# A bias spread through DRAM or by VectorE, and the output in three transfers or four

## The chip, the cores and the metric

The kernel runs on the eight cores of one Trainium2 chip, each with its own TensorE (matmuls), VectorE, ScalarE, GpSimd and SyncE (which issues DMAs). Every core works on 16 of the 128 samples. The metric is the device time of the slowest core, in microseconds, as the median of several runs.

## What is computed

x is (128 samples, 32 positions, 256 features), float32. Four residual layers follow each other; the weights of a sample are chosen by an index of its own.

```python
# layer 0: a gated MLP with low-rank adapters (i0 = itok_B_0_7)
gate = lora(x, Wg, Ag[i0], Bg[i0]); up = lora(x, Wu, Au[i0], Bu[i0])
x = x + lora(silu(gate) * up, Wd, Ad[i0], Bd[i0])
# layer 1 and 2: positions are mixed within a sample
x = x + einsum('bct,bcd->bdt', x, weights1[i0]) + bias[i0][:, :, None]
x = x + einsum('bct,bcd->bdt', x, weights2[i1])
# layer 3: a linear layer with a low-rank adapter
x = x + x @ W.T + scaling[i2] * ((x @ A[i2].T) @ Bm[i2].T)
```

Layers 1 and 2 mix positions and layer 3 mixes features, so the kernel joins layers 1 and 2 to one mixing matrix of 32x32 for each sample, M = (1 + W1)(1 + W2), and applies it after layer 3's linear part. The bias of layer 1 then goes through layer 2 and 3: for each token it is a scalar c (bias times the columns of W2, plus itself), and its part of the output is c times a row r of 256 values, where r depends on the adapter of layer 3.

## The kernel before

Each core has 512 tokens (16 samples of 32 positions), held as 2 blocks of 128 features by 512 tokens; the output has 4 groups of 128 tokens (4 samples each) by 256 features. float32 accuracy is kept by splitting each operand into a high and a low part (`_h`, `_l`): the high part is a copy to fp32r by ScalarE, the low part the difference by VectorE, and three matmuls take the place of one (`three`, lines 372 to 375). The order of every engine is written out by hand, and semaphores join them.

The stages, in TensorE's order (lines 511 to 554): the first factors and the gate and up matmuls for 8 chunks of 128 inner features (`base`, `second_factors`), with `down_first` (p_da) two chunks behind; the mixing matrices (`mix_matrices`); the down projection (`down`, `down_second`), which gives x1 in two halves of features; then layer 3 on x1: `last_first` (p_a3) and `last_base` (p_v) for the four groups, `last_second`, `bias`, and `mix`, whose results p_y are copied to yo and sent out.

VectorE's list (lines 637 to 723) is: splits of the first loads; then for each chunk c the product sg (L675), the split of a later weight piece (L617, `WITHIN`) and h_l (L679), with single steps put in at certain chunks: the transpose of the gathered W1 at c = 4 (L657), the sum c_tok at c = 5 (L660), the low part of r_st at c = 6 (L672), the diagonal blocks on_diag at c = 7 (L666). After the chunks: the mixing matrices prod and mt (L682 to L692), dam and da_l (L695, L698) between `down_first` and `down_second`, x1 (L630) and its low part x_l (L634), m3, v_l, and the copy of group 2 of the output (L723). ScalarE copies the other three groups (L606).

GpSimd prepares what depends on the indices. It gathers rows of three tables, four gathers each (L304): layer 1's weights with the bias (mix1), layer 2's weights transposed (mix2, for the bias) and as they are (mix3, for the mixing). Then come constants (L309 to L324), work on layer 3's weights (L330 to L335), the terms of c (`bias_p`, L340) and the split parts w1_r, w2_r (L346 to L353). Last is the spreading of c. VectorE's c_tok holds c by token along the partitions, one column for a group; the matmul wants it as rows over the tokens, in the places of each sample's adapter. GpSimd writes c_tok to DRAM (L357), waits for it and for the splits up to "rs", reads it back as one row into 96 partitions (L360), and masks and splits it to c_st:

```python
pool.dma_start(c_dram.rearrange("g p -> p g"), c_tok[:])                    # L357
pool.dma_start(c_row[:], c_dram.rearrange("(o g) p -> o (g p)", o=1)
                              .to_broadcast([BR, TOK]))                     # L360
c_hot = c_row * hot_s;  c_st = [high, low, high] of c_hot                   # L362 to L367
```

`bias` (L467) waits for s_cst, which the last of these raises. SyncE issues all large loads at the start and then the output (L259 to L265): group 0, group 1, and groups 2 and 3 together, each after the copies that it needs.

Of the kernel before, what the change touches and what calls it, by code (L numbers as in the profile page):

```python
# [55 lines left out]
OUT = ((0, 1), (1, 2), (2, 4))  # L56

# [4 lines left out]
def build(nc, x_fm, idx, w_a, w_c, w_d, w_3, w_1, w_2t, w_2, scal, c_dram, out):  # L62
    from contextlib import ExitStack
    ctx = ExitStack()
    with ctx:
# [26 lines left out]
        c_row = sb("c_row", [BR, TOK])  # L92
# [57 lines left out]
        hot_s = sb("hot_s", [BR, SPC])  # L150
        c_hot = sb("c_hot", [BR, TOK])
# [18 lines left out]
        d_cw, d_cr = sem("d_cw"), sem("d_cr")  # L170
# [5 lines left out]
        d_w2t = [sem(f"d_w2t{g}") for g in range(GROUPS)]  # L176
# [20 lines left out]
        s_zero, s_w1t, s_diag, s_prod, s_prodsum, s_prodr, s_mt = (  # L197
            sem(n) for n in ("s_zero", "s_w1t", "s_diag", "s_prod", "s_prodsum", "s_prodr", "s_mt"))
# [46 lines left out]
        def _(sp):  # L245
# [13 lines left out]
            for a, b in OUT:  # L259

                sp.wait_ge(s_yo, b - (b > BY_DVE))
                if b > BY_DVE:
                    sp.wait_ge(s_yo_dve, 1)
                sp.dma_start(out[a * P:b * P, :].rearrange("(g p) f -> p g f", p=P), yo[:, a:b]).then_inc(d_out, 16)
            sp.wait_ge(d_out, 16 * len(OUT))  # L265

        @block.gpsimd
        def _(pool):
# [33 lines left out]
            for k, mixed, table, landed in ((0, mix1, w_1, d_w1), (1, mix2, w_2t, d_w2t), (1, mix3, w_2_rows, d_w2)):  # L302
# [41 lines left out]
            for g in range(GROUPS):  # L344
                pool.wait_ge(d_w2[g], 16)
            const(nc.gpsimd.tensor_tensor(both[:, 1], mix3[:], one, ALU.add))  # L346
            pool.wait_ge(s_w1t, 1)
# [432 lines left out]
```

## Time and profile before

| | us |
|---|---|
| median of 3 runs | 75.61 (75.53 to 75.77) |
| the profiled execution | 75.64 |
| its span, slowest core | 73.9 (all cores 72.5 to 73.9) |
| TensorE busy on that core | 69.2 (94%) |
| VectorE, ScalarE, GpSimd busy | 42.1, 30.2, 34.9 |

The span goes from a core's first instruction to its last; some time lies outside it. Every row below is of this one execution. Starts are in microseconds from the start of the core's own span. A row of a timeline has the start, the length and, in brackets, how long the engine had been idle and what released it. Matmuls follow each other faster than one of them lasts, as they are pipelined, so the starts are what to read. Lines (L634) are those of the kernel before.

### The profile page before, as it was taken

What the parts mean: (1) busy time and instruction counts of PE and PEld (TensorE: products, weight loads), DVE (VectorE), ACT (ScalarE), POOL (GpSimd) and SP (SyncE); (2) the same over time, 40 slices, a digit from 0 to 9 for tenths busy, and PEclk for the clock granted to TensorE, in tenths of its full rate; (3) what the DMA queues carried; (4) which work ended last, traced back from release to release, by engine and by line L of the source; (5) the groups of instructions that cost most, each with busy time, mean ns of one, the idle gap of its engine ahead of it and who ended that gap; (6) DMA issues with size and microseconds to landing.
All of it is one profiled execution on the core that took longest, in us unless ns stands there. A gap on an engine that the chain in (4) does not pass through costs nothing.

```text
span 73.9 us, 956 instructions; the slowest of 8 cores (72.5 to 73.9 us)
## 1 busy us (share of the span) xinstructions
PE 69.2 (94%) x322; PEld 56.7 (77%) x322; DVE 42.1 (57%) x74; ACT 30.2 (41%) x53; POOL 34.9 (47%) x58
## 2 busy tenths in 40 slices
PE   5999999999999999999999999999999999699930
PEld 2358888888888888888888888888888888599920
DVE  0075689969829229149496198598033153964720
ACT  5236269298823523357642636310003030324730
POOL 3708788886877879899995000000003007700000
PEclk9999999888888888999999999999999999999999
DMA  0979999999998410000000002100000450000044
GB/s 1 229 198 251 212 292 314 309 282 344 303 314 298 180 44 0 0 0 4 0 0 1 0 0 9 9 0 0 0 0 0 29 78 0 0 0 0 0 142 142
DMA packets 3957, 7.36 MB, mean 100 GB/s; under 512 B 624, under 2 KB 2304, under 8 KB 3952
## 3 DMA queue, kind: packets, MB, share of 16 engines
q1 hardware_dynamic: 3408, 6.82, 29.1%
q0 software_dynamic: 544, 0.49, 6.1%
q14 instruction: 3, 0.02, 0.5%
q8 instruction: 2, 0.03, 0.4%
HBM read 6.78 MB, written 0.53 MB: 99 GB/s over the span
## 4 chain that ended last, share of the span: by engine, by line
PE 91%; DVE 3%; ACT 1%; issue 0%
PE p_down L375 6%; PE p_down L373 6%; PE p_down L374 6%; PE p_mix L508 5%; PE p_gate L416 5%; PE p_gate L417 5%; PE p_up L420 5%; PE p_gate L420 5%; PE p_up L417 4%; PE p_up L416 4%; PE p_down L380 4%; PE p_gate L373 3%; PE p_gate L374 3%; PE p_gate L375 3%; PE p_da L373 3%; PE p_da L375 3%
## 5 line engine op out<-in xcount | busy, mean ns | idle before, releaser
L675 DVE TENSOR_TENSOR sg<-sg,p_up 128x512 f32<-128x512 f32 x8 | 5.5, 687 | 12.0 <-PE p_up L375 12.0
L304 POOL DMA_INDIRECT mix<-w,rows x8 | 9.4, 1176 | 2.4 <-issue 2.1
L617 DVE TENSOR_TENSOR c_l<-raw_c,c_h 128x896 fp32r<-128x896 f32 (+3 forms) x11 | 9.1, 840 | 1.7 <-ACT c_h L563 1.7
L563 ACT CAST c_h<-raw_c 128x896 fp32r<-128x896 f32 (+3 forms) x11 | 8.0, 733 | 3.6 <-DMA raw_c<-w_c 3.6
L360 POOL DMA_DIRECT2D c_row<-c_dram x1 | 0.6, 587 | 16.7 <-DMA c_dram<-c_tok 16.7
L586 ACT ACTIVATE sg<-p_gate 128x512 f32<-128x512 f32 x8 | 4.8, 598 | 8.2 <-PE p_gate L375 6.4
L590 ACT CAST h_h<-sg 128x512 fp32r<-128x512 f32 x8 | 5.0, 621 | 7.7 <-DVE sg L675 5.7
L373 PE MATMUL p_down<-h_h,d_h 128*128 128x512 f32 x16 | 6.2, 390 | 0.0
L375 PE MATMUL p_down<-h_l,d_h 128*128 128x512 f32 x16 | 6.2, 390 | 0.0
L374 PE MATMUL p_down<-h_h,d_l 128*128 128x512 f32 x16 | 6.2, 389 | 0.0
L679 DVE TENSOR_TENSOR h_l<-sg,h_h 128x512 fp32r<-128x512 f32 x8 | 5.7, 716 | 0.0
L416 PE MATMUL p_gate<-x_h,c_h 128*128 128x512 f32 x14 | 5.7, 408 | 0.0
L417 PE MATMUL p_gate<-x_l,c_h 128*128 128x512 f32 x14 | 5.7, 406 | 0.0
L417 PE MATMUL p_up<-x_l,c_h 128*128 128x512 f32 x14 | 5.6, 402 | 0.0
L416 PE MATMUL p_up<-x_h,c_h 128*128 128x512 f32 x14 | 5.6, 402 | 0.0
L508 PE MATMUL p_mix<-const-bfloat16-1.0 128*128 128x512 bf16 x9 | 4.0, 626 | 0.9 <-PEq L773 0.9
L304 POOL DMA_INDIRECT mix<-w_2t,rows x4 | 4.2, 1048 | 1.2 <-issue 1.2
L420 PE MATMUL p_up<-x_h,c_l 128*128 128x512 f32 x14 | 4.5, 403 | 0.0
L420 PE MATMUL p_gate<-x_h,c_l 128*128 128x512 f32 x14 | 4.5, 402 | 0.0
L567 ACT CAST x_h<-x 128x256 fp32r<-128x256 f32 (+1 forms) x3 | 1.4, 478 | 6.0 <-DVE x L630 6.0
L592 ACT CAST da_h<-dam 128x512 fp32r<-128x512 f32 x1 | 0.6, 621 | 7.1 <-DVE dam L695 7.1
L375 PEld LDWEIGHTS p_down<-h_l,d_h 128*128 128x128 f32 x16 | 3.0, 188 | 0.7
(222 smaller groups left out, 178.9 us busy)
## 6 DMA issues: line engine op xcount, KB each, us to landing
raw_c<-w_c SPq DMA_DIRECT2D x6, 448.0 KB
raw_d<-w_d SPq DMA_DIRECT2D x2, 576.0 KB
raw<-w SPq DMA_DIRECT2D x1, 640.0 KB
raw_x<-x_fm SPq DMA_DIRECT2D x2, 256.0 KB, 3.6
raw_c<-w_c SPq DMA_DIRECT2D x2, 192.0 KB, 6.3
raw_a<-w_a SPq DMA_DIRECT2D x2, 128.0 KB, 3.4
raw_c<-w_c SPq DMA_DIRECT2D x2, 128.0 KB, 4.6
raw_c<-w_c SPq DMA_DIRECT2D x1, 256.0 KB, 5.7
```

Of the source, the lines that this page charges most:

```text
L304: nc.gpsimd.indirect_dma_start(out=mixed[:, g, :], out_offset=None, in_=table, in_offset=bass.IndirectOffsetOnAxis(ap=rows[:, k, g:g + 1], ...
L373: nc.tensor.matmul(psum, w_h, m_h, start=start, stop=False)
L374: nc.tensor.matmul(psum, w_l, m_h, start=False, stop=False)
L375: return nc.tensor.matmul(psum, w_h, m_l, start=False, stop=stop)
L416: nc.tensor.matmul(psum[:], c_h[:, c, q[k]], x_h[:, k], start=k == 0, stop=False)
L417: nc.tensor.matmul(psum[:], c_h[:, c, q[k]], x_l[:, k], start=False, stop=False)
L420: nc.tensor.matmul(psum[:], c_l[:, c, q[k]], x_h[:, k], start=False, stop=False)
L508: nc.tensor.matmul(p_mix[:], ones[:, 0:P], ones, start=True, stop=True)
L563: nc.scalar.copy(hi, raw).then_inc(s_hi, 1)
L617: nc.vector.tensor_tensor(lo, raw, hi.bitcast(F32), ALU.subtract).then_inc(s_lo, 1)
L675: nc.vector.tensor_tensor(sg[:, c % 2], sg[:, c % 2], p_up[c % 2][:], ALU.mult).then_inc(s_h, 1)
L679: nc.vector.tensor_tensor(h_l[:, c], sg[:, c % 2], h_h[:, c].bitcast(F32), ALU.subtract).then_inc(s_hlo, 1)
```

## The change

The bias: the transposed W2 is no longer gathered (eight gathers are left, mix1 and mix2, where mix2 is what mix3 was). VectorE transposes it in blocks of 32x32 beside W1, at c = 4, now after both gathers have landed; GpSimd's bias_p waits for both transposes. At c = 6 VectorE transposes c_tok, repeated 32 times, which puts a group's 32 values of each quarter along the free axis on all 32 partitions (c_rows). After mt and ahead of dam it multiplies each quarter with the mask of the adapters (four operations on 32 partitions, hot_s now on all 128 partitions), copies the result into two of c_st's three blocks and subtracts for the third. c_dram, its two transfers and GpSimd's last three operations go.

The output: SyncE sends groups 0, 1 and 2 one by one, group 2 after VectorE's copy; ScalarE itself sends group 3 after its last copy.

```diff
-OUT = ((0, 1), (1, 2), (2, 4))
-            for a, b in OUT:
-                sp.wait_ge(s_yo, b - (b > BY_DVE))
-                if b > BY_DVE:
+            for g in range(GROUPS - 1):
+                if g == BY_DVE:
                     sp.wait_ge(s_yo_dve, 1)
-                sp.dma_start(out[a * P:b * P, :].rearrange("(g p) f -> p g f", p=P), yo[:, a:b]).then_inc(d_out, 16)
-            sp.wait_ge(d_out, 16 * len(OUT))
+                else:
+                    sp.wait_ge(s_yo, g + 1)
+                sp.dma_start(out[g * P:(g + 1) * P, :], yo[:, g]).then_inc(d_out, 16)
+            sp.wait_ge(d_out, 16 * GROUPS)
...
-            for k, mixed, table, landed in ((0, mix1, w_1, d_w1), (1, mix2, w_2t, d_w2t), (1, mix3, w_2_rows, d_w2)):
+            for k, mixed, table, landed in ((0, mix1, w_1, d_w1), (1, mix2, w_2_rows, d_w2)):
...
-            const(nc.gpsimd.tensor_scalar(hot_s[:], idx_f[0:BR, SPC:2 * SPC], q_iota[0:BR], None, ALU.is_equal))
+            nc.gpsimd.tensor_scalar(hot_s[:], idx_f[:, SPC:2 * SPC], q_iota[:], None, ALU.is_equal).then_inc(s_hot, 1)
...
-            for g in range(GROUPS):
-                pool.wait_ge(d_w1[g], 16)
-                pool.wait_ge(d_w2t[g], 16)
-            nc.gpsimd.tensor_tensor(bias_p[:, :, 0:POS], mix2[:], mix1[:, :, POS + 1:], ALU.mult).then_inc(s_bp, 1)
+            pool.wait_ge(s_wt, 2)
+            nc.gpsimd.tensor_tensor(bias_p[:, :, 0:POS], w2_t[:], mix1[:, :, POS + 1:], ALU.mult).then_inc(s_bp, 1)
...
-            pool.wait_ge(s_c, 1)
-                pool.dma_start(c_dram.rearrange("g p -> p g"), c_tok[:]).then_inc(d_cw, 16)
-            pool.wait_ge(d_cw, 16)
-            pool.wait_ge(s_lo, n_split("rs"))
-            pool.dma_start(c_row[:], c_dram.rearrange("(o g) p -> o (g p)", o=1).to_broadcast([BR, TOK])).then_inc(d_cr, 16)
-            pool.wait_ge(d_cr, 16)
-            const(nc.gpsimd.tensor_tensor(c_hot[:].rearrange("p (s t) -> p s t", t=POS),
-                                          c_row[:].rearrange("p (s t) -> p s t", t=POS),
-                                          hot_s[:].unsqueeze(2).to_broadcast([BR, SPC, POS]), ALU.mult))
-            const(nc.gpsimd.tensor_copy(c_st[:], c_hot[:]))
-            low = slice(POS, 2 * POS)
-            nc.gpsimd.tensor_tensor(c_st[low], c_hot[low], c_st[low].bitcast(F32), ALU.subtract).then_inc(s_cst, 1)
-            pool.wait_ge(s_cst, 1)
...
+            act.wait_ge(s_yo, GROUPS - 1)
+            act.dma_start(out[(GROUPS - 1) * P:, :], yo[:, GROUPS - 1]).then_inc(d_out, 16)
...
                         dve.wait_ge(d_w1[g], 16)
-                    nc.vector.transpose(w1_t[:], mix1[:, :, 0:POS]).then_inc(s_w1t, 1)
+                        dve.wait_ge(d_w2[g], 16)
+                    nc.vector.transpose(w1_t[:], mix1[:, :, 0:POS]).then_inc(s_wt, 1)
+                    nc.vector.transpose(w2_t[:], mix2[:]).then_inc(s_wt, 1)
...
                 if c == CH - 2:
+                    dve.wait_ge(s_c, 1)
+                    nc.vector.transpose(c_rows[:], c_tok[:].unsqueeze(2).to_broadcast([P, GROUPS, POS])).then_inc(s_crow, 1)
...
+            dve.wait_ge(s_crow, 1)
+            dve.wait_ge(s_hot, 1)
+            for j in range(SPG):
+                q = slice(POS * j, POS * (j + 1))
+                own = hot_s[q].rearrange("a (g j) -> a g j", j=SPG)[:, :, j].unsqueeze(2).to_broadcast([POS, GROUPS, POS])
+                nc.vector.tensor_tensor(c_hot[:, :, j], c_rows[q], own, ALU.mult).then_inc(s_chot, 1)
+            dve.wait_ge(s_chot, SPG)
+            c_whole = c_hot[:].rearrange("a g j t -> a (g j t)")
+            for i in (0, 2):
+                nc.vector.tensor_copy(c_st[i * POS:(i + 1) * POS], c_whole).then_inc(s_chi, 1)
+            dve.wait_ge(s_chi, 2)
+            nc.vector.tensor_tensor(c_st[POS:2 * POS], c_whole, c_st[0:POS].bitcast(F32), ALU.subtract).then_inc(s_cst, 1)
             dve.wait_ge(s_da, 1)
```

VectorE's order behind the chunks, before (prod is the product of the mixing matrices, mt its blocks on the diagonal, dam the masked p_da):

```order
L687 TENSOR_TENSOR prod_r<-prod,prod_r 128x128 [waits s_prodr]
L692 COPY mt<-prod_r 32x8x32 [waits s_zero,s_prodr]
L692 COPY mt<-prod_r 32x8x32 x3
L695 TENSOR_TENSOR dam<-p_da,mask 128x512 [waits s_da]
L698 TENSOR_TENSOR da_l<-dam,da_h 128x512 [waits s_dahi]
```

and now:

```order
L669 TENSOR_TENSOR prod_r<-prod,prod_r 128x128 [waits s_prodr]
L674 COPY mt<-prod_r 32x8x32 [waits s_zero,s_prodr]
L674 COPY mt<-prod_r 32x8x32 x3
L681 TENSOR_TENSOR c_hot<-c_rows,hot_s 32x4x32 [waits s_hot,s_crow]
L681 TENSOR_TENSOR c_hot<-c_rows,hot_s 32x4x32 x3
L685 CAST c_st<-c_hot 32x512 [waits s_chot]
L685 CAST c_st<-c_hot 32x512
L687 TENSOR_TENSOR c_st<-c_hot,c_st 32x512 [waits s_chi]
L689 TENSOR_TENSOR dam<-p_da,mask 128x512 [waits s_da]
L692 TENSOR_TENSOR da_l<-dam,da_h 128x512 [waits s_dahi]
```

Seven operations stand between mt and dam now, ahead of the wait for p_da.

GpSimd's end, before (both and w_r are the parts of the mixing matrices, c_row, c_hot and c_st the spread bias):

```order
L353 TENSOR_TENSOR w_r<-both,w_r 128x4x32
L357 DMA c_dram<-c_tok 128x4x1 [waits s_c]
L360 DMA c_row<-c_dram 96x512 [waits s_lo,d_cw]
L362 TENSOR_TENSOR c_hot<-c_row,hot_s 96x512 [waits d_cr]
L365 CAST c_st<-c_hot 96x512 [waits s_pool]
L367 TENSOR_TENSOR c_st<-c_hot,c_st 32x512 [waits s_pool]
L65 UNCONDITIONAL_BRANCH [waits s_cst]
```

and now, from bias_p on:

```order
L334 TENSOR_TENSOR bias_p<-w_t,mix 128x4x32 [waits s_wt]
L335 COPY bias_p<-mix 128x4
L338 TENSOR_TENSOR both<-mix,ident 128x128
L339 TENSOR_TENSOR both<-w_t,ident 128x128 [waits s_pool]
L340 CAST w_r<-both 128x128 [waits s_pool]
L341 CAST w_r<-both 128x4x32
L343 TENSOR_TENSOR w_r<-both,w_r 128x128 [waits s_both]
L344 TENSOR_TENSOR w_r<-both,w_r 128x4x32
L63 UNCONDITIONAL_BRANCH
```

GpSimd's program ends with the parts of the mixing matrices; nothing of it comes after c_tok.

## Rows read from the trace of the kernel before

**Rows 1.** Spans and mean granted TensorE clock of three cores.
```profile
core 0: 73.9 us, clock 0.962
...
core 2: 73.4 us, clock 0.961
...
core 4: 72.5 us, clock 1.000
```

**Rows 2.** Chain that ended last, core 0: start us, us, engine, tile, line.
```profile
63.10 1.55 DVE x_l L634
```

**Rows 3.** Timeline of TensorE, cores 0, 1, 2: start us, us, operation [idle before <-releaser].
```profile
62.01 0.28 PE L373 MATMUL p_gate<-x_h,l_h 128*128 128x256 f32 x1
...
64.69 0.39 PE L373 MATMUL p_gate<-x_h,l_h 128*128 128x256 f32 x1 [0.74 <-DVE x_l L634]
...
70.53 0.28 PE L375 MATMUL p_down<-v_l,mt 128*128 128x256 f32 x1
...
62.58 0.28 PE L373 MATMUL p_gate<-x_h,l_h 128*128 128x256 f32 x1
...
70.57 0.28 PE L375 MATMUL p_down<-v_l,mt 128*128 128x256 f32 x1
...
62.62 0.28 PE L373 MATMUL p_gate<-x_h,l_h 128*128 128x256 f32 x1
...
70.16 0.28 PE L375 MATMUL p_down<-v_l,mt 128*128 128x256 f32 x1
```

**Rows 4.** VectorE by form, core 3, then core 0: busy us, mean ns | idle.
```profile
L634 DVE TENSOR_TENSOR x_l<-x,x_h 128x256 fp32r<-128x256 f32 x2 | 0.8, 422 | 0.1
...
L687 DVE TENSOR_TENSOR prod_r<-prod,prod_r 128x128 fp32r<-128x128 f32 x1 | 0.3, 293 | 0.0
```

**Rows 5.** Timeline of GpSimd, core 0.
```profile
56.59 0.59 POOL L360 DMA_DIRECT2D c_row<-c_dram  x1 [16.70 <-DMA c_dram<-c_tok]
61.29 1.04 POOL L362 TENSOR_TENSOR c_hot<-c_row,hot_s 96x512 f32<-96x512 f32 x1 [4.11 <-DMA c_row<-c_dram]
...
63.09 1.27 POOL L367 TENSOR_TENSOR c_st<-c_hot,c_st 32x512 fp32r<-32x512 f32 x1
```

**Rows 6.** Timeline of ScalarE and VectorE, core 0; then DMA issues, KB, us to landing.
```profile
70.84 0.37 ACT L606 COPY yo<-p_down 128x256 f32<-128x256 f32 x1 [0.34 <-PE p_down L375]
...
70.49 0.42 DVE L723 COPY yo<-p_da 128x256 f32<-128x256 f32 x1 [0.71 <-PE p_da L375]
...
out<-yo SPq DMA_DIRECT2D x2, 128.0 KB, 1.8
out<-yo SPq DMA_DIRECT2D x1, 256.0 KB, 2.3
...
scal_p<-scal POOLq DMA_DIRECT2D x1, 0.5 KB, 3.8
```

**Rows 7.** Busy time and DMA in a stretch of the end, core 0; last number GB/s.
```profile
72.25:72.75 0.50, 0.00 (x0) 0.00 (x0) 0.00 (x0) 0.00 (x0) 0.00 (x0) 1.00 1.03 348
```

**Rows 8.** Timeline of VectorE, then of TensorE, core 0.
```profile
50.56 1.23 DVE L692 CAST mt<-prod_r 32x256 fp32r<-32x256 f32 x4
54.73 0.69 DVE L695 TENSOR_TENSOR dam<-p_da,mask 128x512 f32<-128x512 f32 x1 [2.94 <-PE p_da L375]
56.10 0.69 DVE L698 TENSOR_TENSOR da_l<-dam,da_h 128x512 fp32r<-128x512 f32 x1 [0.69 <-ACT da_h L592]
...
57.93 0.39 PE L373 MATMUL p_down<-da_h,d_h 128*128 128x512 f32 x1
```

**Rows 9.** Timeline of VectorE, core 0, chunk 4.
```profile
29.53 0.30 DVE L657 STREAM_TRANSPOSE w_t<-mix 128x128 f32<-128x128 f32 x1
32.29 0.69 DVE L675 TENSOR_TENSOR sg<-sg,p_up 128x512 f32<-128x512 f32 x1 [2.45 <-PE p_up L375]
```

**Rows 10.** The page, costliest groups: busy us, mean ns | idle before, releaser.
```profile
L304 POOL DMA_INDIRECT mix<-w_2t,rows x4 | 4.2, 1048 | 1.2 <-issue 1.2
```

**Rows 11.** Timeline of TensorE, core 4.
```profile
36.98 0.36 PE L458 MATMUL p_down<-rs_h,ones_r 128*96 128x256 f32 x1 [1.01 <-DVE rs_l L617]
```

More of the change, by code:

```diff
@@ L91, in build @@
             pass
-        c_row = sb("c_row", [BR, TOK])
+        c_hot = sb("c_hot", [POS, GROUPS, SPG, POS])
         with nc.sbuf_tensor("rs", [P, 2, D], F32) as rs:
@@ L138, in build @@
         mix2 = sb("mix2", [P, GROUPS, POS])
-        mix3 = sb("mix3", [P, GROUPS, POS])
         w1_t = sb("w1_t", [P, GROUPS, POS])
+        w2_t = sb("w2_t", [P, GROUPS, POS])
         both = sb("both", [P, 2, GROUPS, POS])
@@ L149, in build @@
         rs_h, rs_l = (sb(f"rs_{s}", [P, 2, D], F32R) for s in "hl")
-        hot_s = sb("hot_s", [BR, SPC])
-        c_hot = sb("c_hot", [BR, TOK])
+        hot_s = sb("hot_s", [P, SPC])
+        c_rows = sb("c_rows", [P, GROUPS, POS])
         r_st = sb("r_st", [BR, D], F32R)
@@ L169, in build @@
         d_a = [sem(f"d_a{k}") for k in range(KC)]
-        d_cw, d_cr = sem("d_cw"), sem("d_cr")
         d_c0k = [sem(f"d_c0k{k}") for k in range(KC)]
@@ L175, in build @@
         d_w1 = [sem(f"d_w1{g}") for g in range(GROUPS)]
-        d_w2t = [sem(f"d_w2t{g}") for g in range(GROUPS)]
         d_w2 = [sem(f"d_w2{g}") for g in range(GROUPS)]
@@ L195, in build @@
         s_w3i, s_rs, s_both, s_bp, s_cst = (sem(n) for n in ("s_w3i", "s_rs", "s_both", "s_bp", "s_cst"))
-        s_zero, s_w1t, s_diag, s_prod, s_prodsum, s_prodr, s_mt = (
-            sem(n) for n in ("s_zero", "s_w1t", "s_diag", "s_prod", "s_prodsum", "s_prodr", "s_mt"))
+        s_zero, s_wt, s_hot, s_crow, s_chot, s_chi, s_diag, s_prod, s_prodsum, s_prodr, s_mt = (
+            sem(n) for n in ("s_zero", "s_wt", "s_hot", "s_crow", "s_chot", "s_chi", "s_diag", "s_prod", "s_prodsum", "s_prodr", "s_mt"))
         def chunk(c, a, b):
@@ L335, in _ @@
             nc.gpsimd.tensor_scalar(rs[:, 1], raw_3[:, B3:B3 + D], a1[:], scal_p[:], ALU.mult, ALU.mult).then_inc(s_rs, 1)
-            for g in range(GROUPS):
-                pool.wait_ge(d_w1[g], 16)
-                pool.wait_ge(d_w2t[g], 16)
-            nc.gpsimd.tensor_tensor(bias_p[:, :, 0:POS], mix2[:], mix1[:, :, POS + 1:], ALU.mult).then_inc(s_bp, 1)
+            pool.wait_ge(s_wt, 2)
+            nc.gpsimd.tensor_tensor(bias_p[:, :, 0:POS], w2_t[:], mix1[:, :, POS + 1:], ALU.mult).then_inc(s_bp, 1)
             nc.gpsimd.tensor_copy(bias_p[:, :, POS], mix1[:, :, POS]).then_inc(s_bp, 1)
             one = ident32[:].unsqueeze(1).to_broadcast([P, GROUPS, POS])
[L344 to L347, printed above, removed]
+            const(nc.gpsimd.tensor_tensor(both[:, 1], mix2[:], one, ALU.add))
             const(nc.gpsimd.tensor_tensor(both[:, 0], w1_t[:], one, ALU.add))
```

1 line of the change is left out of this document (removed).

## The prediction

> **What bounds the kernel now.** I read the cores first, then the chain of work that ended last, then each engine's timeline. The eight cores do the same work and the time follows the slowest. In the profiled execution that is core 0 with 73.9 us; core 2 took 73.4 [rows 1]. This execution took 75.64 us, so 1.74 us lie outside the span, and it stands 0.03 us above the median of the runs, 75.61. I make the sum against 75.64.
>
> The chain is TensorE for 91% of the span, matmul behind matmul. On core 0 it has one break: VectorE's x_l at 63.10 takes 1.55 us [rows 2], and TensorE waits 0.74 us for it [rows 3]. That operation is a subtraction of 128x256, and on core 3 the two of this form take 422 ns each [rows 4]. What runs beside it on core 0 is GpSimd's last step of the bias chain: c_st starts at 63.09 and takes 1.27 us [rows 5]. On core 3 GpSimd was done before. The bias has nothing to do with x_l; its chain only ends there because of two transfers through DRAM: GpSimd waited 16.70 us for the write of c_tok and 4.11 us for reading it back [rows 5]. The bias itself is not late: c_st is ready at 64.36, and its first reader on TensorE comes over 4 us later.
>
> What the delay costs TensorE is seen from the first matmul on x1 to the last matmul. Core 0: 70.53 - 62.01 = 8.52 us; core 1: 70.57 - 62.58 = 7.99; core 2, which has no delay: 70.16 - 62.62 = 7.54 [rows 3]. So 0.98 us are lost on core 0, 0.45 on core 1, nothing on core 2.
>
> Behind the last matmul come 3.3 us in which TensorE does nothing. ScalarE's copy of the last tile ends at 71.21, SyncE issues 256 KB at once, and they land 2.3 us later; a transfer of 128 KB lands after 1.8 [rows 6]. The last bytes move at 348 GB/s [rows 7].
>
> **The change, part by part.**
>
> 1. GpSimd loses the DRAM round trip and its three last operations, 61.29 to 64.36 on core 0 [rows 5]. It then runs nothing beside x_l, which goes back to 0.42 us and ends at 63.52, before the matmuls in front of it are all issued; core 2 shows the stretch without a wait, so nothing else is late there. Every core then needs 7.54 us for it. Cores 0, 1 and 2 start their last matmul at 62.01, 62.58 and 62.62 plus 7.54: 69.55, 70.12 and 70.16. The slowest is now core 2, which gains nothing by this, so the span goes from core 0's 73.9 to core 2's 73.4: 0.5 us, about half of what core 0 gets back.
>
> 2. VectorE gets seven operations between mt and dam. In that gap it waits 2.94 us for TensorE's p_da [rows 8]. Four multiplications of 32x128: the nearest row is a subtraction of 128x128 at 293 ns [rows 4], so 1.17 us. Two casts of 32x512: the four casts of 32x256 take 1.23 us together [rows 8], 0.31 each, and a subtraction of 512 takes 0.69 [rows 8]; a cast of 256 is cheaper than the 0.42 of a subtraction of 256 [rows 4], so I stay nearer to the first with 0.45, and 0.90 for both. One subtraction of 32x512: 0.69, as da_l. Sum 2.76 us, which fits in 2.94. Bounds: with casts at 0.31 it is 2.5; with all seven at 0.69 it is 4.8, which is 1.9 too late for dam. da_l ends at 56.79 and TensorE wants it at 57.93 [rows 8], so 1.1 us of this would still be hidden and 0.8 would stop TensorE at down_second(0). I take the value in the middle of what the nearest rows say and count 0; were the cover used up, each further microsecond would be one of the whole time.
>
> 3. The transposes take 0.30 us each, as the one of before, which stands ahead of a wait of 2.45 us [rows 9]. The second, for W2, lies in the same wait, and that of c_tok stands two chunks later ahead of the same kind of wait for p_up. Bounds: 0 and, if these covers were gone, 0.6; I count 0. The first now also waits for the W2 gathers, but they are issued earlier than before, because the four gathers of the transposed table ahead of them are gone: 4.2 us and 1.2 of idle time [rows 10].
>
> 4. Four gathers fewer bring all of GpSimd's constants these 5.4 us forward. Core 0 never waited for them. Core 4 did, 1.01 us for rs_l [rows 11], but its span of 72.5 is not the slowest [rows 1]. I count 0.
>
> 5. Output: four transfers of 128 KB in place of two and one of 256. SyncE takes the third when VectorE's copy ends at 70.91, ScalarE the last when its own copy ends at 71.21 [rows 6]. If ScalarE's issue works as SyncE's does, the last lands after 1.8 us instead of 2.3, a gain of 0.5; by the bytes, 0.75 us of movement at 348 GB/s become 0.38 [rows 7], a gain of 0.38. On the other side the bound is a loss (below). I take 0.4, as the bytes are the surer reading.
> A rule of the Trainium skill weighs this lower. The page DMA: Bandwidth & Descriptors, section "Anatomy of one DMA", fits one DMA as about 2.0 us and the bytes at 436 GB/s. By this estimate half of 256 KB saves 0.30 us, and the sum would be 0.1 us higher. The trace has 1.8 us for a whole transfer of 128 KB, less than the 2.3 of the fit.
>
> Sum: 75.64 - 0.5 - 0.4 = **74.7 us**, 1.2% below the median.
>
> **The rivals.**
>
> - *The tail gives nothing* (0.13). The third and the fourth transfer start only 0.30 us apart [rows 6] and use the same DMA engines. If their packets mix so that both land late, or if ScalarE issues 0.4 us more slowly, only the first term stays: 75.1. Against it: each needs the engines for 0.38 us, so they overlap by 0.1 at most.
> - *The contention moves instead of going* (0.07). GpSimd's elementwise work comes 5 us earlier, beside VectorE's splits of the weights. VectorE idles about 2.5 us in a chunk there [rows 9], which speaks against it, but a late rs_l did cost core 4 its 1.01 us [rows 11]. If the slowest core got such a wait: 74.7 + 1.0 = 75.7, about as before.
> The Trainium skill, SBUF — State Buffer, section "Who interferes with whom", says that a VectorE instruction with two SBUF inputs and a GpSimd instruction that reads SBUF exclude each other. The delayed x_l agrees with it (1.55 us beside 1.27 of GpSimd), and by that rule the splits could be met by the same.
> - *ScalarE's queue starts cold* (0.08), the case of the other side. The kernel never issued from ScalarE before, and this one transfer ends the program. GpSimd's early transfer of 0.5 KB took 3.8 us to land [rows 6], 2.0 more than 128 KB on SyncE at the end. If ScalarE's takes 3.8: 75.64 - 0.5 + (3.8 - 2.3) = 76.6, slower by 1.0. It decides from 2.8 us on, where the loss eats the 0.5 of the first term. Against it: those 3.8 us belong to another queue and to the start, when all loads begin at once.
> - *VectorE's block overruns* (0.03): at the 4.8 us of the upper bound it costs 0.8, and the sum is 75.5, no change.
> - *The change is larger* (0.10). Cores 0 and 2 had a mean granted clock of 0.96 where core 4 had 1.00 and needed 72.5 us [rows 1]. If the slowest core of an execution lies half way between core 2 and core 4, it ends 0.5 us earlier: 74.2.
>
> **How the numbers follow.** The forecast has 0.59. The range goes from 74.1, the larger change with a tail gain of 0.5, to 75.3, the first term alone with 0.2 for a scatter as among the runs of before. It leaves out the cases of 75.5 and above, 0.18 together. A measurement of this kernel can tell about 0.3%, 0.23 us, from no change. Faster by more than that, below 75.38: forecast, larger change and nearly all of the first rival, 0.59 + 0.10 + 0.12 = 0.81. Within it: the overrun and most of the cases at 75.7 that scatter downwards, 0.08. Slower: the cold queue and the rest, 0.11.
>
> **What would show it.** Right: GpSimd's last instruction near 35 us; x_l of 128x256 at 0.42 us on all cores; 7.5 us from the first x1 matmul to the last matmul on all of them; the seven new operations ending before p_da; the span ending some 2.3 us behind the last copy instead of 2.7. Wrong: an x_l above 0.5 us, a TensorE wait for dam or da_l, or a ScalarE transfer that lands later than 2.2 us after its issue. The forecast as a whole fails if the slowest core is set by its wait for the first loads or by its clock, which nothing here touches.

## The result, and the profile after

The kernel after takes **74.78 us** (median of 4 runs, 74.30 to 76.16), the one before 75.69 (median of 4, 75.53 to 77.49). The ratio is 0.986, 95% interval 0.982 to 0.990: 1.4% faster. Predicted were 74.7 us in a range of 74.1 to 75.3. The total agrees, but single steps missed, in both directions. Medians count every run, while ratios and their intervals compare fast runs alone (without those in which one die had a lower granted clock than the other or the time lay over 1.5% above the fastest), so the two need not agree, and there is no ratio for the f kernels below, which had one die at 0.96 throughout.

The profiled execution took 74.30 us, its slowest core 72.2, so 2.1 us lie outside the span, where before 1.74 did. The cores first (compare [rows 1]):

```profile
core 0: 71.4 us, clock 1.000
core 1: 71.2 us, clock 0.992
core 2: 71.3 us, clock 0.995
...
core 4: 72.2 us, clock 1.000
```

Then TensorE on cores 0 and 4, as in [rows 3]: the first matmul on x1 and the start of the last one.

```profile
60.48 0.28 PE L349 MATMUL p_gate<-x_h,l_h 128*128 128x256 f32 x1
...
68.02 0.28 PE L351 MATMUL p_down<-v_l,mt 128*128 128x256 f32 x1
...
61.55 0.28 PE L349 MATMUL p_gate<-x_h,l_h 128*128 128x256 f32 x1
...
69.08 0.28 PE L351 MATMUL p_down<-v_l,mt 128*128 128x256 f32 x1
```

From one to the other it is 68.02 - 60.48 = 7.54 us on core 0 and 69.08 - 61.55 = 7.53 on core 4; all eight cores have 7.53 or 7.54. Before they ranged from 7.53 to 8.52, mean 7.93. That is what the first step promised.

The slowest cores of the two profiled executions add up like this, with the prediction's own core 2 between them (a tail is the time from the start of the last matmul to the end of the span):

| | start of x1 | stretch | tail | outside | sum |
|---|---|---|---|---|---|
| before, core 0 | 62.01 | 8.52 | 3.37 | 1.74 | 75.64 |
| predicted, core 2 | 62.62 | 7.54 | 2.84 | 1.74 | 74.74 |
| after, core 4 | 61.55 | 7.53 | 3.12 | 2.10 | 74.30 |

(2.84 is core 2's 73.4 - 70.16 less the 0.4 of the output.) The stretch came out to 0.01 us. Three terms did not: the start of x1 was 1.07 earlier, the tail 0.28 longer, and 0.36 us more lay outside the span. Core 4 is the slowest by a wait for the first loads, which the change leaves as they were (us in total, times, longest); core 1, without one, started x1 at 60.34.

```profile
PE p_down L356 <- ACT a_h L539: 1.3, 2, 1.1
```

That x1 started earlier on core 0, 60.48 instead of 62.01, has a plain cause in this pair of profiles: the clock. Busy time by stretch, core 0, before and then after (engines PE, PEld, DVE, ACT, POOL with instructions, granted clock, DMA share, GB/s):

```profile
12.00:24.00 12.00, 12.00 (x48) 9.97 (x47) 9.37 (x13) 7.36 (x12) 9.56 (x9) 0.84 0.99 310
24.00:36.00 12.00, 12.00 (x52) 9.95 (x51) 6.70 (x11) 5.91 (x9) 10.92 (x20) 0.93 0.10 35
...
12.00:24.00 12.00, 12.00 (x55) 9.94 (x54) 10.23 (x15) 7.72 (x13) 9.74 (x13) 1.00 0.99 303
24.00:36.00 12.00, 12.00 (x55) 9.91 (x54) 7.25 (x12) 6.15 (x9) 10.76 (x18) 1.00 0.11 41
```

TensorE was busy all the time in both, but was granted 0.84 and 0.93 of its full 2.4 GHz before and 1.00 after: 48 and 52 matmuls against 55 and 55. After, core 0 even stood 0.9 us for a first load (a_h), before it had no such wait, and still x1 came 1.53 us earlier. Before, core 4 had 1.00 too, and so had most cores in the executions of the e and g experiments below; their mean spans compare those. Whether the change has a part in the clock is open. In these a core had a mean clock between 0.95 and 0.99 in 24 of 368 cases for the kernel before (their mean span is 75.0 us) and in 3 of 96 for e4, but only in 6 of 472 for the kernels with the bias on VectorE. The mean spans leave these cores out, so a gain by them would come on top.

VectorE's block, core 0, as in [rows 8], and x_l:

```profile
49.04 1.24 DVE L674 CAST mt<-prod_r 32x256 fp32r<-32x256 f32 x4
50.31 1.22 DVE L681 TENSOR_TENSOR c_hot<-c_rows,hot_s 32x128 f32<-32x128 f32 x4
51.56 0.87 DVE L685 CAST c_st<-c_hot 32x512 fp32r<-32x512 f32 x2
52.46 0.68 DVE L687 TENSOR_TENSOR c_st<-c_hot,c_st 32x512 fp32r<-32x512 f32 x1
53.20 0.69 DVE L689 TENSOR_TENSOR dam<-p_da,mask 128x512 f32<-128x512 f32 x1
...
61.58 0.76 DVE L612 TENSOR_TENSOR x_l<-x,x_h 128x256 fp32r<-128x256 f32 x2
```

The four products take 1.22 us together, the two casts 0.87, the subtraction 0.68, with the gaps 2.83 from 50.31 to 53.14. dam follows after 0.06, no more late than before: from dam to the first matmul on x1 it was 62.01 - 54.73 = 7.28 us before and is 60.48 - 53.20 = 7.28 now. x_l's two halves take 0.76 together, at the undisturbed size on every core.

The end, core 0: SyncE's three issues, VectorE's copy, ScalarE's last copy and its issue, then the issues with KB and time to landing (compare [rows 6]).

```profile
67.66 1.32 SPq L260 DMA_DIRECT2D out<-yo  x3
...
67.98 0.42 DVE L717 COPY yo<-p_da 128x256 f32<-128x256 f32 x1 [0.71 <-PE p_da L351]
...
68.33 0.37 ACT L582 COPY yo<-p_down 128x256 f32<-128x256 f32 x1 [0.34 <-PE p_down L351]
68.73 0.37 ACTq L584 DMA_DIRECT2D out<-yo  x1
...
out<-yo SPq DMA_DIRECT2D x3, 128.0 KB, 2.0
...
out<-yo ACTq DMA_DIRECT2D x1, 128.0 KB, 2.3
```

And the bytes of the end, by windows (last number GB/s), as in [rows 7]:

```profile
69.20:69.70 0.50, 0.00 (x0) 0.00 (x0) 0.00 (x0) 0.00 (x0) 0.00 (x0) 1.00 0.79 262
69.70:70.20 0.50, 0.00 (x0) 0.00 (x0) 0.00 (x0) 0.00 (x0) 0.00 (x0) 1.00 1.03 338
70.20:70.70 0.50, 0.00 (x0) 0.00 (x0) 0.00 (x0) 0.00 (x0) 0.00 (x0) 1.00 0.18 60
```

Last, the DMA queues on the page (packets, MB, share of 16 engines):

```profile
q0 software_dynamic: 320, 0.22, 2.8%
q10 hardware_dynamic: 144, 0.13, 0.5%
...
q14 instruction: 2, 0.02, 0.1%
```

q0 carried 544 packets before and carries 320: the gathers and the two transfers that are gone. q14 carries instructions, 2 pieces within the span where before there were 3. That line turned out to matter.

### The profile page after: what moved, and what is told of

Read it like the earlier page. It is cut to its first block, busy times and chain, and to the rows that moved or that the text cites. A ratio compares the mean times of both kernels' runs of the same rounds, so it can differ in the third digit from the quotient of the medians.

```text
span 72.2 us, 950 instructions; the slowest of 8 cores (70.9 to 72.2 us)
## 1 busy us (share of the span) xinstructions
PE 67.2 (93%) x322; PEld 54.2 (75%) x322; DVE 43.7 (61%) x83; ACT 30.1 (42%) x53; POOL 24.4 (34%) x49
## 4 chain that ended last, share of the span: by engine, by line
PE 83%; DMA 9%; SPq 2%; ACT 2%; issue 0%
DMA raw_x<-x_fm 9%; PE p_down L351 6%; PE p_down L349 6%; PE p_down L350 6%; PE p_up L393 4%; PE p_gate L393 4%; PE p_gate L392 4%; PE p_up L396 4%; PE p_gate L396 4%; PE p_up L392 4%; PE p_gate L350 3%; PE p_gate L349 3%; PE p_gate L351 3%; PE p_da L349 3%; PE p_da L350 3%; PE p_da L351 3%
## 5 line engine op out<-in xcount | busy, mean ns | idle before, releaser
L300 POOL DMA_INDIRECT mix<-w,rows x8 | 8.6, 1074 | 2.4 <-issue 2.1
L592 DVE CAST x_h<-raw_x 128x256 fp32r<-128x256 f32 x2 | 0.6, 320 | 4.9 <-DMA raw_x<-x_fm 4.9
L350 PEld LDWEIGHTS p_down<-h_h,d_l 128*128 128x128 f32 x16 | 3.0, 188 | 0.6
```

What stands on the lines that cost most here:

```text
L300: nc.gpsimd.indirect_dma_start(out=mixed[:, g, :], out_offset=None, in_=table, in_offset=bass.IndirectOffsetOnAxis(ap=rows[:, k, g:g + 1], ...
L350: nc.tensor.matmul(psum, w_l, m_h, start=False, stop=False)
```

## The experiments

Each kernel was timed beside runs of the kernel before on the same chip. Runs of one chip share those (the e's, the f's, the g's). Since the slowest of eight cores scatters by more than a microsecond, two quantities tell more than the ratio: the **mean span** over all cores and executions, and the **time outside the span** (device time less the slowest core's span), which repeats closely. For the kernel before the latter is 1.74 or 1.75 in the median on every chip.

### The change again, and its two halves

e1_after is the changed kernel. e2_bias_only has the new bias and the old output; e4_output_only the reverse; e3_four_by_sync has the new bias and sends all four groups from SyncE.

```diff
 # e2_bias_only, against the kernel after
+OUT = ((0, 1), (1, 2), (2, 4))
+            for a, b in OUT:
+                sp.wait_ge(s_yo, b - (b > BY_DVE))
...
-            act.wait_ge(s_yo, GROUPS - 1)
-            act.dma_start(out[(GROUPS - 1) * P:, :], yo[:, GROUPS - 1]).then_inc(d_out, 16)
```

```diff
 # e3_four_by_sync, against the kernel after
-            for g in range(GROUPS - 1):
+            for g in range(GROUPS):
...
-                    sp.wait_ge(s_yo, g + 1)
+                    sp.wait_ge(s_yo, g + 1 - (g > BY_DVE))
...
-            act.dma_start(out[(GROUPS - 1) * P:, :], yo[:, GROUPS - 1]).then_inc(d_out, 16)
```

```diff
 # e4_output_only, against the kernel before
-            for a, b in OUT:
+            for g in range(GROUPS - 1):
...
+            act.wait_ge(s_yo, GROUPS - 1)
+            act.dma_start(out[(GROUPS - 1) * P:, :], yo[:, GROUPS - 1]).then_inc(d_out, 16)
```

Expected of e1_after:

> The changed kernel once more, as the measure for the three beside it. Every core needs 7.5 us from its first matmul on x1 to its last matmul, the time is 74.7 us, and the time outside the span is again near 2.1 us (74.30 - 72.2 in its first profile) where before it was 1.74. If those 2.1 us were an accident of one execution, this one shows anything from 1.7 to 2.1.

Expected of e2_bias_only:

> The bias spread by VectorE, the output in three transfers by SyncE as before. Theory A (ScalarE's transfer costs time outside the span, and inside it saves little): outside the span 1.7 us, 3.27 us from the last matmul to the end, 7.5 us for the stretch; the time is 0.2 us BELOW that of the changed kernel, about 74.5. Theory B (the terms of the prediction: 0.5 by the bias, 0.4 by the output): the time is 0.4 us above the changed kernel, 75.1. Theory C (the time outside the span belongs to the bias part): outside the span 2.1 here too.

Expected of e3_four_by_sync:

> The changed kernel with all four transfers issued by SyncE. The fourth is issued about 0.15 us later than by ScalarE, as SyncE is still busy with the third, and should land after 1.8 to 1.9 us. Theory A: outside the span 1.7 us, end of the span 3.05 to 3.2 us behind the last matmul, time 0.3 below the changed kernel, 74.4. Theory B (ScalarE's queue costs nothing of its own): 0.1 us above the changed kernel, 74.9.

Expected of e4_output_only:

> The kernel before with the new output alone (fourth transfer by ScalarE). Theory A: outside the span 2.1 us, x_l still delayed by 0.5 to 1.1 us on some cores, and the time 0.1 to 0.3 us above the kernel before. Theory B: 0.4 us below the kernel before, 75.2.

| | median us (runs) | ratio, 95% interval | mean span | outside |
|---|---|---|---|---|
| before | 76.10 (29) | | 72.97 +- 0.06 | 1.75 |
| e1_after | 75.39 (6) | 0.989 (0.975 to 1.002) | 71.82 +- 0.09 | 2.14 |
| e2_bias_only | 75.18 (12) | 0.997 (0.990 to 1.003) | 71.94 +- 0.06 | 2.11 |
| e3_four_by_sync | 75.50 (12) | 1.001 (0.994 to 1.008) | 71.90 +- 0.07 | 2.14 |
| e4_output_only | 75.72 (12) | 0.994 (0.988 to 1.001) | 72.81 +- 0.08 | 1.73 |

(Mean spans with their standard error, over cores whose granted clock was at least 0.99, some 40 to 220 of each.) The ratios of the halves are inconclusive: none of these four intervals leaves 1 out. The other columns are not. The bias part alone takes 1.03 +- 0.08 us off the span and adds 0.36 outside it; the output part takes 0.16 +- 0.10 off and adds nothing. So Theory A, that the ScalarE transfer brings the time outside the span, falls: e3 without that transfer has 2.14, e4 with it 1.73. The time belongs to the bias part, as Theory C said. The medians alone would have misled: e2's lies 0.2 below e1's, as Theory A had it, and e4's 0.4 below that of before, as Theory B had it.

The output half also shows what the DRAM round trip costs when it is later than in the first profile. e4_output_only: GpSimd on core 3 as in [rows 5], then TensorE's wait (us in total, times, longest) on core 3; then TensorE's wait on core 6 with VectorE's operation behind it, and TensorE's wait on core 7.

```profile
59.66 0.59 POOL L360 DMA_DIRECT2D c_row<-c_dram  x1 [18.23 <-DMA c_dram<-c_tok]
64.68 1.17 POOL L362 TENSOR_TENSOR c_hot<-c_row,hot_s 96x512 f32<-96x512 f32 x1 [4.44 <-DMA c_row<-c_dram]
...
66.67 1.26 POOL L367 TENSOR_TENSOR c_st<-c_hot,c_st 32x512 fp32r<-32x512 f32 x1
...
PE p_gate L467 <- POOL c_st L367: 0.8, 1, 0.8
...
PE p_gate L373 <- DVE x_l L636: 0.9, 1, 0.9
...
60.93 0.69 DVE L636 TENSOR_TENSOR x_l<-x,x_h 128x512 fp32r<-128x512 f32 x1 [0.69 <-ACT x_h L567]
...
PE p_up L417 <- issue: 1.5, 1, 1.5
```

On core 3 c_st was ready at 67.93, and TensorE stood 0.8 us for the bias itself; its stretch was 8.78, core 4's 9.02, the mean of the cores 8.25. From the end of the write's issue to the data read back it was 19.5 to 22.3 us on the cores of the first profile and 22.3 to 25.0 here: if the round trip ends 3 us later, its result is late and not only in the way. The waits on cores 6 and 7 are of other kinds. The x_l on core 6 is that of the first half (128x512), which took its undisturbed 0.69 us while GpSimd computed nothing; its sum x had started late, for a reason that the trace doesn't name. Core 7 stood 1.53 us at 25 us for nothing that the profile shows.

For the tail, e3_four_by_sync, core 1:

```profile
67.19 1.80 SPq L260 DMA_DIRECT2D out<-yo  x4
...
67.86 0.37 ACT L582 COPY yo<-p_down 128x256 f32<-128x256 f32 x1 [0.34 <-PE p_down L351]
```

Four issues of SyncE take 1.80 us, three took 1.32 in the kernel after: it needs about 0.45 for each, though the copies come 0.36 apart. Measured from the end of the last copy, mean of eight cores, in us:

| | last byte | end of the span |
|---|---|---|
| before | 1.83 | 2.60 |
| e2_bias_only, old output | 1.84 | 2.61 |
| e3_four_by_sync | 1.82 | 2.59 |
| e1_after | 1.70 | 2.50 |
| after, first profile | 1.71 | 2.51 |
| e4_output_only | 1.70 | 2.46 |

Splitting the last transfer gives next to nothing by itself (e3 against e2: 0.02); letting ScalarE issue it gives 0.11 (e1 against e3), and both together 0.13 (e4 against before). The Trainium skill, DMA: Bandwidth & Descriptors, section "Issuing engines are not separate DMA queues", says that transfers of several engines run on the same 16 DMA engines and that a second issuing engine saves only the sequencer's time. The runs agree, with 0.11 to 0.13 us.

### What adds 0.36 us outside the span

The first guess was that GpSimd now ends too early. f1_late_memset gives GpSimd a last word at the end; f3_round_trip_kept makes the two transfers again, to a tile that nobody reads, and f4_twelve_gathers gathers the transposed W2 again, likewise unread. f2_beside_x_low is another question: it puts GpSimd's last subtraction back beside x_l, into a spare tile, when all else is as after. What f2, f3 and f4 add is extra work, and none of the computation is left out.

```diff
 # f1_late_memset, at the end of GpSimd's program
+            pool.wait_ge(s_y, 1)
+            nc.gpsimd.memset(late[:], 0.0).then_inc(s_late, 1)
+            pool.wait_ge(s_late, 1)
```

```diff
 # f2_beside_x_low, at the end of GpSimd's program
+            pool.wait_ge(s_cst, 1)
+            pool.wait_ge(s_x1hi, 2)
+            nc.gpsimd.tensor_tensor(spare[:], c_hot[...], c_st[0:POS].bitcast(F32), ALU.subtract).then_inc(s_late, 1)
```

```diff
 # f3_round_trip_kept, at the end of GpSimd's program
+            pool.wait_ge(s_c, 1)
+            with nc.allow_non_contiguous_dma(reason="512 words, once"):
+                pool.dma_start(c_dram.rearrange("g p -> p g"), c_tok[:]).then_inc(d_cw, 16)
+            pool.wait_ge(d_cw, 16)
+            pool.wait_ge(s_lo, n_split("rs"))
+            pool.dma_start(c_row[:], c_dram[...].to_broadcast([BR, TOK])).then_inc(d_cr, 16)
+            pool.wait_ge(d_cr, 16)
```

```diff
 # f4_twelve_gathers
-            for k, mixed, table, landed in ((0, mix1, w_1, d_w1), (1, mix2, w_2_rows, d_w2)):
+            for k, mixed, table, landed in ((0, mix1, w_1, d_w1), (1, mix_t, w_2t, d_w2t), (1, mix2, w_2_rows, d_w2)):
...
+            for g in range(GROUPS):
+                pool.wait_ge(d_w2t[g], 16)
```

Expected of f1_late_memset:

> The changed kernel and one write of 128x1 by GpSimd that waits for the first result of the last matmuls. The second runs showed that the time outside the span is 2.1 us in every kernel with the bias on VectorE and 1.74 in every kernel with the DRAM round trip, whoever issues the output. Theory D (it grows because GpSimd is done at 35 us and idles to the end): here 1.75 us, and the time 0.3 us below the changed kernel. Theory E (it comes from what GpSimd no longer moves through DRAM, or from something else in the program): 2.1 us, the time as the changed kernel's.

Expected of f2_beside_x_low:

> The changed kernel and one subtraction of 32x512 by GpSimd that starts when the second high part of x1 is there, as VectorE's x_l does; its result goes nowhere. Theory (a two-input instruction of GpSimd beside it stretches x_l): x_l of 128x256 takes 1.0 to 1.6 us instead of 0.42 on all cores, TensorE waits 0.3 to 0.9 us for it, the stretch is 8.0 to 8.5 us instead of 7.53, and the spans are 0.5 to 1.0 us longer. Rival (x_l was long for another reason, such as DMA traffic of the round trip): 0.42 us and 7.53 us.

Expected of f3_round_trip_kept:

> The changed kernel that still writes c_tok to DRAM and reads it back into a tile nobody uses; the bias goes through VectorE. It tells the two halves of the chain apart. Theory (what cost time was GpSimd's arithmetic beside x_l and the lateness of c_st, not the transfers): stretch 7.53 us on all cores, spans as the changed kernel's, 71.7 on average over the cores. Rival (the transfers disturb the core): spans near 72.5. Time outside the span: 1.75 if it belongs to GpSimd's late work or to the transfers, 2.1 if it is neither.

Expected of f4_twelve_gathers:

> The changed kernel with the four gathers of the transposed table put back, into a tile nobody uses. Theory: GpSimd's constants come 5.4 us later and now and then a core waits for rs_l, but on average over the cores the span grows by 0.2 us at most (71.7 to 71.9). Rival (the gathers cost more, as they run beside the loads): 72.2 or more. Time outside the span 2.1 us under both.

| | median us (runs) | mean span | outside | moving piece of q14, all cores, us |
|---|---|---|---|---|
| before | 75.92 (7) | 73.13 +- 0.11 | 1.75 | 33 to 35 (first profile) |
| f1_late_memset | 76.05 (5) | 73.36 +- 0.12 | 1.74 | 0.6 to 0.8 behind the span |
| f2_beside_x_low | 76.50 (6) | 73.39 +- 0.13 | 1.89 | 65 to 68 |
| f3_round_trip_kept | 75.14 (6) | 72.59 +- 0.11 | 1.74 | 59 to 61 |
| f4_twelve_gathers | 75.75 (6) | 72.84 +- 0.13 | 1.70 | 28 to 32 |

(Mean spans over cores with a clock of at least 0.95; die 0 had 0.96, die 1 0.98 in all of them.) f1: outside came back to 1.74, but the span grew: its tail was 3.66 us where after has 3.20, so nothing was gained, where a gain of 0.3 us had been expected. f3: 1.74, with the stretch at 7.53 on all cores. f4: 2.1 had been expected and 1.70 came, with GpSimd done early. That is a miss: an early end of GpSimd is not the cause.

What the kernels with 2.1 outside have in common is in the queue of instructions. Each execution brings three pieces on q14. Each is 8 KB. Two come at 41 to 47 us in every kernel; the other one moves. Here it is for core 0, before and then after, each in a window that holds it alone (packets, MB, share of the DMA engines):

```profile
core 0 of [0, 1, 2, 3, 4, 5, 6, 7], span 73.9 us
...
q14 instruction: 1, 0.01, 1.9%
...
core 0 of [0, 1, 2, 3, 4, 5, 6, 7], span 71.4 us
...
q14 instruction: 1, 0.01, 6.6%
```

Before, it arrives between 33 and 34 us, in the middle of GpSimd's work. After, GpSimd's program is shorter, and the piece comes between 72.5 and 73.0, when the span of 71.4 is over. In after, e1, e2, e3, g1 and g4 (the g kernels follow below) it comes 1.5 to 1.85 us behind the end of the core's span, and the time outside is 2.08 to 2.14 in the median. In before, e4, f3 and f4 it comes within the span, and outside are 1.70 to 1.75. f2 has it within the span too, but 1.89 outside, which nothing here explains. The Trainium skill, DMA: Bandwidth & Descriptors, section "Queues, rings and completion order", counts row 14 of the queues as the runtime's own, for refills among other things. The name of the queue in these traces ("q14 instruction") agrees.

For the contention, f2_beside_x_low, core 1: GpSimd's spare subtraction, x_l, and TensorE's wait.

```profile
64.43 1.46 POOL L349 TENSOR_TENSOR spare<-c_hot,c_st 32x512 fp32r<-32x512 f32 x1 [29.98 <-ACT x_h L550]
...
64.32 1.86 DVE L619 TENSOR_TENSOR x_l<-x,x_h 128x256 fp32r<-128x256 f32 x2
...
PE p_down L356 <- DVE x_l L619: 0.3, 1, 0.3
```

The 0.76 us of the two halves become 1.86 as soon as GpSimd subtracts 32x512 beside them, the stretch is 8.13 on average of the cores instead of 7.53, and TensorE waits 0.3 for x_l on every core. Compared with f3 on the same chip the mean span is 0.80 +- 0.17 us longer. The Trainium skill, SBUF — State Buffer, section "Who interferes with whom", has it that a VectorE instruction with two SBUF inputs and a GpSimd instruction that reads SBUF exclude each other; 0.76 against 1.86 agrees. f3 is the counterpart: with the two transfers alone, without arithmetic, the stretch stays at 7.53 on every core. (The changed kernel itself did not run on that chip, so what the transfers cost elsewhere isn't measured.)

### Moving the piece, the output by two engines, and the block doubled

g2_padded adds eight writes of 128x1 to the end of GpSimd's program, near 35 us, where nobody waits. g3_padded_alternate also lets ScalarE issue group 1 behind its second copy and group 3 behind its last, with groups 0 and 2 left to SyncE. g4_block_twice runs VectorE's new block a second time, extra work that gives the same values, to see whether the 2.94 us of cover [rows 8] were real.

```diff
 # g2_padded, at the end of GpSimd's program
+            for _ in range(8):
+                const(nc.gpsimd.memset(pad[:], 0.0))
```

```diff
 # g3_padded_alternate, g2_padded and
-            for g in range(GROUPS - 1):
+            for g, s, n in ((0, s_yo, 1), (BY_DVE, s_yo_dve, 1)):
...
+                if g == 1:
+                    act.wait_ge(s_yo, 2)
+                    act.dma_start(out[P:2 * P, :], yo[:, 1]).then_inc(d_out, 16)
```

```diff
 # g4_block_twice: the block follows itself
+            dve.wait_ge(s_cst, 1)
+            for j in range(SPG):
...
+            nc.vector.tensor_tensor(c_st[POS:2 * POS], c_whole, c_st[0:POS].bitcast(F32), ALU.subtract).then_inc(s_cst, 1)
...
-            pe.wait_ge(s_cst, 1)
+            pe.wait_ge(s_cst, 2)
```

Expected of g1_after, the changed kernel again:

> The changed kernel as the measure for the three beside it on this chip: 2.1 us outside the span, one fetch of instructions of 8 KB about 1.5 us behind the span's end, 1.7 us from the last copy to the last byte of the output.

Expected of g2_padded:

> The changed kernel with eight writes of 128x1 at the end of GpSimd's program (at 35 us), each waited for. The traces show that the three kernels with 2.1 us outside the span fetch a piece of GpSimd's instructions 1.5 us behind the span's end, and that the others, whose GpSimd program is longer, have fetched it before (at 33 to 35 us in the kernel before, at 28 with twelve gathers, at 59 to 67 with late work). Theory (the time outside grew because that fetch fell to the end): the fetch comes before 45 us, 1.74 us outside the span, the time 0.35 us below the changed kernel's. Rival (the fetch is only a companion, or eight instructions are too few): 2.1 us and the same time as the changed kernel.

Expected of g3_padded_alternate:

> The padded kernel, with groups 1 and 3 sent by ScalarE and groups 0 and 2 by SyncE. In the changed kernel the third transfer starts only when SyncE is done with the second, and the fourth's bytes queue behind it: the last byte is written 1.69 us after the last copy where 0.93 us to the first byte and 0.38 us of bytes give 1.31. Theory: 1.35 to 1.5 us from the last copy to the last byte, less 0.07 because ScalarE's copy of group 3 starts later, so 0.15 to 0.3 us below the padded kernel. Rival (the DMA engines themselves set the pace, 512 KB in 1.9 us): still 1.65 to 1.7 us, no gain.

Expected of g4_block_twice:

> The changed kernel with VectorE's block of seven operations done twice, 2.8 us more ahead of dam. The block ends just as p_da is ready (dam starts 0.06 us behind it), and da_l had 1.1 us to spare. Theory: dam comes 2.8 us later, TensorE stops 1.6 to 1.7 us at down_second(0), the stretch from x1 on stays 7.5 us, and spans and time grow by 1.65 us. Rival (there is more cover than that, for instance because TensorE's later waits shrink): less than 1.0 us.

| | median us (runs) | ratio, 95% interval | mean span | outside |
|---|---|---|---|---|
| before | 77.00 (17) | | 73.14 +- 0.06 | 1.74 |
| g1_after | 75.08 (13) | 0.991 (0.986 to 0.996) | 71.78 +- 0.06 | 2.12 |
| g2_padded | 74.07 (6) | 0.978 (0.972 to 0.985) | 71.61 +- 0.08 | 1.77 |
| g3_padded_alternate | 74.66 (7) | 0.988 (0.981 to 0.995) | 71.72 +- 0.09 | 1.76 |
| g4_block_twice | 76.76 (3) | 1.017 (1.007 to 1.026) | 73.78 +- 0.13 | 2.12 |

(The mean spans are again of cores at a clock of at least 0.99.)

g2_padded's page, queue of instructions:

```profile
q14 instruction: 3, 0.02, 0.1%
```

All three pieces are inside the span again, the moving one at 26 to 29 us (28 on core 0), and the time outside is 1.77 instead of 2.12. Eight writes that nobody needs take 0.35 us off the kernel. **This version beats both kernels**, 2.2% below the one before by the ratio. Five of its six runs (73.89 to 74.20, and one of 75.50) lie below every run of the changed kernel on this chip (74.41 at the lowest). Its median is 1.0 below the changed kernel's; 0.35 of that is the time outside, 0.17 +- 0.10 the mean span, and the rest is scatter of the slowest core, of which 6 runs say little: g3, padded in the same way, has 74.66.

g3_padded_alternate, core 1, SyncE's issues and ScalarE's copies and issues:

```profile
67.97 1.11 SPq L258 DMA_DIRECT2D out<-yo  x2
...
67.93 0.37 ACT L582 COPY yo<-p_down 128x256 f32<-128x256 f32 x1
68.33 0.37 ACTq L585 DMA_DIRECT2D out<-yo  x1
68.75 0.37 ACT L582 COPY yo<-p_down 128x256 f32<-128x256 f32 x1 [0.45 <-PE p_down L351]
69.15 0.34 ACTq L587 DMA_DIRECT2D out<-yo  x1
```

SyncE has two issues instead of three, and none stands in another's way: the last byte comes 1.42 us behind the last copy and the end of the span 2.18, in place of 1.71 and 2.46 in g2. The tail is shorter by 0.29 as forecast, but the time is not: 0.15 to 0.3 below g2's was expected, and the median lies 0.6 above it, with a mean span 0.11 +- 0.12 longer. In g3's profiled execution, its second slowest (76.55), the waits for the first loads were longer, 1.12 us in a core's mean against 0.49 in g2's; that they took the gain in the other runs too isn't shown. Whether this version is the faster one stays open.

g4_block_twice, core 0, TensorE's wait and the last operations of the doubled block:

```profile
PE p_down L349 <- DVE da_l L703: 1.6, 1, 1.6
...
55.84 0.68 DVE L698 TENSOR_TENSOR c_st<-c_hot,c_st 32x512 fp32r<-32x512 f32 x1
56.55 0.69 DVE L700 TENSOR_TENSOR dam<-p_da,mask 128x512 f32<-128x512 f32 x1
57.93 0.69 DVE L703 TENSOR_TENSOR da_l<-dam,da_h 128x512 fp32r<-128x512 f32 x1 [0.68 <-ACT da_h L568]
```

dam starts at 56.55, right behind the second block, and TensorE stops 1.6 us for da_l, on all eight cores. The block then costs its whole length less what was still hidden: 2.83 - 1.6 = 1.2 us, close to the 1.1 which the prediction had counted behind the gap (56.79 to 57.93). The mean span rises by 2.0 +- 0.14 against g1, where 1.65 had been expected. In the profiled executions x1 starts 1.91 later, of which the wait for da_l is 1.58 and longer waits for the first loads 0.07; the rest stays open.

## Why the prediction was right, and where it was not

- **x_l and GpSimd (step 1): the mechanism was right, the size too small.** The stretch is 7.53 us on every core, as forecast, and f2 puts the delay back with one subtraction. But the step took the bias itself as never late, on one execution where 4 us were to spare. e4 shows TensorE waiting 0.8 us for c_st on two cores. With its executions of before and after on one chip the bias part takes 1.03 +- 0.08 us off the mean span, twice the 0.5. The stretch accounts for 0.4 (first profile, 7.93 against 7.53) to 0.7 of it (e4, 8.25). The remaining 0.3 or more lie ahead of x1: in the mean of the cores e4 starts it at 61.39 and e2 at 61.01, with nearly the same waits for first loads (0.77 and 0.79). Of these 0.38 us, 0.31 are the two single waits of e4 on cores 6 and 7 shown above, (0.94 + 1.53) / 8. One execution can't say whether the old bias chain brings such waits or they are chance. The rs_l wait of [rows 11] was another loss ahead of x1 in the first profile, but e4 had none. And f4, which gathers the third table again, has a mean span 0.25 +- 0.18 us above f3's, too little to tell from nothing.
- **The slowest core** was taken to be core 2 with a start of 62.62. It had a granted clock of 0.96 in that execution, and after none had. This gave 1.07 us that the forecast had only as its rival "the change is larger". The prediction itself said that it fails as a whole if the slowest core is set by its wait for the first loads or by its clock. Both happened. Before, cores 0 to 2 with their clock of 0.96 set it, and core 5, at the full clock but with 2.4 us of waits for the first loads, was only 0.1 us behind them (73.8). After, core 4 set it with its 1.3 us for a_h. That the total fitted is luck in this part.
- **VectorE's block (step 2): right.** 2.83 us against 2.76, with 1.22 for the products (1.17), 0.87 for the casts (0.90), 0.68 for the subtraction (0.69), at no cost; g4 shows that the cover was real and where it ends.
- **Transposes and gathers (steps 3 and 4):** no wait of TensorE for what they feed appears on any core. They stand at 0 as forecast, unless a part of the 0.4 above is theirs. The rival in which the contention moves to the splits of the weights did not come either: TensorE waits for no rs_l in any kernel with the bias on VectorE.
- **Output (step 5): the term that failed.** 0.4 was predicted, and 0.1 came: 0.13 by the last byte, 0.16 +- 0.10 by e4's mean span. The step counted only the bytes of the last transfer, 0.38 us for 128 KB. But the last two transfers follow each other in one stream on the same engines. SyncE takes 0.45 us for each issue, so its third starts near 68.54 (67.66 + 2 x 0.44), 0.14 us after VectorE's copy ends and not at once, and ScalarE's bytes come behind it at 338 GB/s. From the first byte (0.22 us ahead of the last copy's end) to the last one, the 512 KB took 2.05 us before, 1.93 after and 1.75 with alternating engines, where the first byte came 0.33 ahead; at the 348 GB/s of [rows 7] they need 1.51 at the least. So what bounds the end is when the stream starts and whether an issue waits for another, as g3's shorter tail shows, and not the size of the last piece, as e3 shows. ScalarE's transfer landed 2.0 to 2.3 us after its issue, not 1.8; later than 2.2 was one of the prediction's own signs of being wrong, and core 0 of the first profile shows it. The span ended 2.51 us behind the last copy in the mean of the cores, where 2.3 had been named, and 2.60 before. The fit that the prediction cites is one of transfers issued by GpSimd; its 0.30 us for half of 256 KB did not come for SyncE either (0.02 in e3). The first rival, "the tail gives nothing", came nearer to the mechanism, as it had the last two transfers delay each other on the same engines, and was given 0.13.
- **Time outside the span:** taken as constant at 1.74, it rose to 2.10. No rival had this.
- **The cold queue:** its issue took 0.37 us and landed after 2.3 at most, where 3.8 was the fear. It didn't happen.

So the right total is in part luck, a sum of errors of both signs: a span shortened by more than predicted, less 0.3 of tail that did not come, less 0.36 outside the span.

## What to carry to other kernels

Work on a side engine costs something at the place where it ends, not where it is needed: ask what it runs beside there, and look at more than one execution before a transfer through DRAM is called in time. When the output leaves in pieces, the pieces form one stream: what counts is when the first byte starts and that no issue waits for another. And compare the device time with the slowest span before and after: here a shorter program of one engine went with a load of instructions behind the end, outside everything that the spans show.

## What was not expected of the hardware

- A piece of 8 KB on q14 came behind the end of the span when GpSimd's program was shorter, and the time outside was then 2.08 to 2.14 us instead of 1.70 to 1.77 (f2: 1.89). Eight writes of 128x1 brought it back. That the piece is the cause rests on the kernels, which line up this way, and on g2, the only one made for it; f1 shows that with the piece still last the time can show in the span instead (tail 3.66). What the piece holds, and what decides when it is fetched, no run shows.
- A write of 512 words to DRAM by GpSimd was waited for 16.70 us in [rows 5] and 18.23 in e4. On core 5 of before it took only 7.44, but the read behind it then took 14.28 instead of 4.11, so that the round trip as a whole was 22.3 us, no shorter. Why, no run shows.
- SyncE issues one output transfer of 128 KB each 0.45 us. With copies of 0.37 us by ScalarE this makes the issuing, for a moment, the slowest part of the chain.
